# Two attentions and a mixture of experts on one core: query and key columns of the next iteration turned by VectorE, GpSimd and DMA instead of TensorE, with other places in the order

## The chip, the cores and the metric

The kernel runs on 1 core of one Trainium2 chip. The metric is the device time of the one launch in microseconds (us). A profiled execution also has a span, from its first to its last instruction; the time of the same execution is a little longer than its span.

## What is computed

The input `x` holds 2 sequences of 1024 tokens with 128 features. After a layer norm, two branches are added to `x`:

```
x = L0_attn_x;  xn = _layernorm(x)
x = x + attn(xn) + ffn(xn)
attn: 16 heads of 8; q and k scaled to length 1; softmax over all keys (called "cosine" here)
ffn:  y = xn + causal_attention(rmsnorm(xn) * g1) @ wo   # rotary q, k; 16 query heads, 4 key heads
      y = y + moe(rmsnorm(y) * g2)                       # 4 experts, the best 2, hidden size 384
```

So each sequence has 16 cosine heads with all 1024x1024 scores and 16 causal heads with half of them.

## The kernel before

Five instruction streams are written out by hand, one function per engine in `build`; they meet in semaphores (`wait_ge`, `then_inc`). There is a start (norm, projections, rotation; up to about 53 us), a loop over 8 iterations (2 sequences x 4 groups of 4 heads), and a tail (experts). The change is in the loop.

**One iteration** has 52 steps (`ALL_STEPS`): 32 cosine steps, then 20 causal steps. In `score_step` TensorE writes the scores of two or four heads for 128 keys and up to 512 queries into two banks of PSUM; ScalarE takes the exponential of a step in one instruction (L773) into `probs`. Two cosine steps, or one or two causal ones, make a unit, whose product with the values, `value_unit` (L1382), TensorE makes some steps later, at the steps listed in `UNIT_STEPS` (a number of 52 or more lies in the next iteration). VectorE turns and normalises the sums after the last unit of a half (`transpose_sums`, `normalise`). GpSimd zeroes the triangle of each diagonal unit (L649) and pads the values of the next iteration.

**Jobs.** Causal scores need the row maximum first. It comes from 18 "max" jobs an iteration: TensorE fills two banks with scores (`fill_banks`, L1300), VectorE reduces them (`empty_max`, L935 and L939). A "neg_max" job turns the maxima on TensorE (L1330); SyncE then lays them out as two rows of `q_causal_t` with four DMAs (L503), and the first causal step, step 32, waits for these (`neg_max_laid`). The places of the jobs are hand-written tables: a pair (step, 0 or 1) within the iteration, 1 meaning behind that step's value units; a negative step lies in the iteration before.

**Columns for the next iteration.** `parts_cos` and `parts_rope` hold queries and keys with tokens on partitions (each number split in a rounded half and a rest). The scores need them with features on partitions. For that there are two "cos" and two "rope" jobs an iteration. Each is four 128x128 transposes on TensorE (`fill_banks`, L1316 and L1320) into one bank, and one VectorE copy with rounding (`empty_banks`, L996) to `parts_t`. Then SyncE lays the rows out: `lay_out_rope` (14 DMAs) for the causal heads, `lay_out_cos` (20 DMAs) for the cosine heads, all through `copy_rows` (L437). The first max job of an iteration waits for the first (`rope_laid`), step 0 for the second (`cos_laid`). Iteration 0 gets its columns in the start.

**SyncE's queue** is in order. In iteration `it` it has: `lay_out_rope(it+1)`; in iteration 4 also 16 DMAs of finished attention, in iteration 5 the three DMAs of the expert weights; then the four of the maxima; `lay_out_cos(it+1)`; and in iterations 3 and 7 again 16 of attention (`move_attention`, L480).

**Banks.** A planner at build time (`_take`) gives each step two and each job one or two of seven PSUM banks, those free longest by its table of steps. From that come the waits of TensorE: a step whose banks were last used two steps ago waits for that exponential, one with banks from further back lets TensorE run further ahead.

## Time and profile before

| | us |
|---|---|
| three runs | 639.13, 640.70, 643.86; median 640.7 |
| the profiled execution: its time | 640.34 |
| its span | 638.6 |
| start, up to the first score step | 52.8 |
| loop, to the last score step | 437.8 (52.8 to 490.6) |
| from there to the end | 148.0 |

Rows of the profile name an instruction by engine and line, with what it writes and reads. "busy" is the time in which an engine executed. "[... <- X]" is the idle time before an instruction and what ended it. In the rows of windows the stretch stands first, then its length, the busy times of TensorE, its weight loads, VectorE, ScalarE and GpSimd (instructions in brackets), the granted TensorE clock as a share of 2.4 GHz, the share of DMA and GB/s. Iterations are told by the first TensorE instruction of step 0: iteration 3 from 226.7 to 278.8 us, and so on.

### The profile page before, as it was taken

The page shows a single profiled execution, that of the slowest core. Times are in us where ns is not written, and L with a number is a line of the kernel's source. Part 1 is how long each engine was busy: PE and PEld are TensorE (multiplying, and loading weights), DVE is VectorE, ACT ScalarE, POOL GpSimd, SP SyncE. Part 2 cuts the span into 40 slices and gives each one's busy share as a digit, 9 for nine tenths or more (in the row PEclk, how much of TensorE's full clock was granted, in tenths as well). Part 3 has the DMA queues.
Part 4 walks back from the last instruction along what each step waited for, and adds up shares of the span by engine and source line. Part 5 has one row for each costly group of instructions (what it writes and reads, how often), then busy time and mean ns, then how long its engine had stood idle before and what let it go on. Part 6 is the DMA issues. An engine that isn't in the chain of part 4 may idle for free.

```text
span 638.6 us, 11779 instructions
## 1 busy us (share of the span) xinstructions
PE 595.2 (93%) x4094; PEld 276.3 (43%) x4094; DVE 379.1 (59%) x1094; ACT 456.6 (71%) x531; POOL 106.3 (17%) x257
## 2 busy tenths in 40 slices
PE   6879978999999999999999999999897999999996
PEld 5655323333433333343343343334332566666664
DVE  5799787556477467657646746646631384543433
ACT  1549767898998998999999899898878533422221
POOL 5387002100400210210240030021012210000000
PEclk8989999999999999999999999999999899999999
DMA  4003113212221330442326223030002100000000
GB/s 93 1 1 51 20 31 58 36 27 42 34 47 19 51 50 4 73 65 48 58 31 179 36 34 51 12 60 1 1 8 40 24 1 17 1 16 1 17 1 16
DMA packets 35304, 21.63 MB, mean 34 GB/s; under 512 B 24496, under 2 KB 31920, under 8 KB 35248
## 3 DMA queue, kind: packets, MB, share of 16 engines
q1 hardware_dynamic: 32848, 20.60, 18.4%
q8 instruction: 34, 0.56, 0.4%
q10 hardware_dynamic: 2400, 0.30, 0.3%
q14 instruction: 22, 0.18, 0.1%
HBM read 3.84 MB, written 1.05 MB: 8 GB/s over the span
## 4 chain that ended last, share of the span: by engine, by line
PE 72%; ACT 13%; DVE 10%; issue 4%; DMA 1%; SPq 0%; DVEq 0%; ACTq 0%
PE ps L1382 26%; PE ps L1363 18%; ACT probs L773 12%; PE ps L1469 7%; PE ps L1454 6%; PE ps L1455 6%; PE ps L1300 5%; DVE masked_scores L935 1%; PE ps L1316 1%; DVE parts_cos L923 1%; PE ps L1320 1%; DVE parts_rope L917 1%; DVE xn L873 1%; DVE probs L1236 1%; DMA x_tok<-in_x 1%
## 5 line engine op out<-in xcount | busy, mean ns | idle before, releaser
L773 ACT ACTIVATE probs<-ps 128x1024 f32<-128x1024 f32 (+2 forms) x416 | 384.9, 993 | 51.7 <-PE ps L1363 47.2
L935 DVE CUSTOM_DVE_ANT_0 masked_scores<-ps,mask_q 128x384 bf16<-128x384 f32 (+3 forms) x256 | 111.6, 487 | 41.6 <-PE ps L1300 41.2
L1382 PE MATMUL ps<-probs,v_cos_pad 128*32 128x512 f32 x1024 | 134.7, 604 | 0.3
L1363 PE MATMUL ps<-q_cos_t,k_cos_t 64*128 64x512 f32 x512 | 113.7, 462 | 4.7 <-ACT probs L773 2.3
L649 POOL TENSOR_SCALAR_AFFINE_SELECT probs<-probs 128x512 f32<-128x512 f32 x64 | 40.3, 641 | 375.1 <-ACT probs L773 375.1
L939 DVE TENSOR_REDUCE neg_piece<-ps 128x1 f32<-128x512 f32 x128 | 82.3, 685 | 33.8 <-PE ps L1300 33.6
L1363 PEld LDWEIGHTS ps<-q_cos_t,k_cos_t 64*128 64x128 f32 x512 | 47.3, 184 | 109.8 <-ACT probs L773 96.3
L820 ACT ACTIVATE probs<-ps 128x512 f32<-128x512 f32 x48 | 28.6, 596 | 82.2 <-PE ps L1455 74.6
L1382 PE MATMUL ps<-probs,v_causal_pad 128*32 128x512 f32 (+3 forms) x768 | 76.8, 494 | 0.3
L1236 DVE TENSOR_TENSOR probs<-probs,ps 128x512 f32<-128x512 f32 x48 | 33.0, 687 | 65.0 <-ACT probs L820 60.5
L1363 PE MATMUL ps<-q_causal_t,k_causal_t 64*128 64x512 f32 (+3 forms) x384 | 64.0, 399 | 7.2 <-ACT probs L773 4.9
L1300 PE MATMUL ps<-k_causal_t,q_causal_t 33*128 33x512 f32 (+3 forms) x384 | 62.8, 362 | 8.4 <-ACT probs L773 4.5
L1363 PEld LDWEIGHTS ps<-q_causal_t,k_causal_t 64*128 64x128 f32 x384 | 31.9, 184 | 65.1 <-ACT probs L773 59.5
L1454 PE MATMUL ps<-probs,parts_cos 128*128 128x512 f32 x96 | 50.4, 607 | 0.2
L1455 PE MATMUL ps<-probs,parts_cos 128*128 128x512 f32 x96 | 49.4, 596 | 0.0
L1469 PEld LDWEIGHTS ps<-parts_rope,probs 128*128 128x128 f32 x384 | 44.6, 192 | 10.0 <-DVE probs L1236 9.5
L1469 PE MATMUL ps<-parts_rope,probs 128*128 128x128 f32 x384 | 45.8, 276 | 1.8 <-DVE probs L1236 1.7
L1300 PEld LDWEIGHTS ps<-k_causal_t,q_causal_t 33*128 33x128 f32 x384 | 35.1, 186 | 23.7 <-ACT probs L773 20.5
L1042 DVE STREAM_TRANSPOSE sums_q<-ps 128x512 f32<-128x512 f32 x32 | 22.9, 716 | 32.7 <-PE ps L1382 31.8
L1382 PEld LDWEIGHTS ps<-probs,v_cos_pad 128*32 128x32 f32 x1024 | 21.4, 108 | 36.1 <-issue 30.8
L1382 PEld LDWEIGHTS ps<-probs,v_causal_pad 128*32 128x32 f32 x768 | 18.1, 108 | 25.8 <-issue 18.0
L1455 PEld LDWEIGHTS ps<-probs,parts_cos 128*128 128x128 f32 x96 | 18.5, 193 | 23.5 <-issue 23.5
(150 smaller groups left out, 426.0 us busy)
## 6 DMA issues: line engine op xcount, KB each, us to landing
...
parts_cos<-in_w SPq DMA_DIRECT2D x2, 768.0 KB, 5.5
x_tok<-in_x SPq DMA_DIRECT2D x4, 256.0 KB, 4.3
...
```

The source lines that it names most:

```text
L649: pool.affine_select(out=triangle, in_=triangle, compare_op=ALU.is_ge, fill=0.0, base=0, pattern=[[0, GROUP], [1, P]], channel_multiplier= ...
L773: act.activation(step_probs(n), step_scores(n), ACT.Exp).then_inc(probs_ready, 1)
L820: act.activation(gated[k % 2], ps[:, k % 2, :], ACT.Silu).then_inc(experts_done["silus"], 1)
L935: ins = dve.tensor_tensor_reduce(out=masked_scores[:, head % 2, at:at + keys], in0=scores, in1=mask_q[:, BANK - keys:BANK], scale=-1.0, sc ...
L939: ins = dve.tensor_reduce(to, scores, AX.X, ALU.max, negate=True)
L1236: dve.tensor_tensor(hidden[e % 2][:, h, :], gated[k % 2], ps[:, 2 + k % 2, :], ALU.mult)\
L1300: ins = pe.matmul(aux(m + i)[:, at - keys:at], rounded(q_causal_t[it % 2][rows, pair, t * P:(t + 1) * P]), rounded(k_causal_t[it % 2][rows ...
L1363: ins = pe.matmul(slot(n)[:, i, at:at + width], rounded(keys[:, j * P:(j + 1) * P]), rounded(queries[:, q0:q0 + width]), start=True, stop= ...
L1382: ins = pe.matmul(acc[32 * h:32 * h + 32, lo:], v, unit_probs(n)[:, h, lo:], start=j == 0, stop=True, skip_group_check=True)
L1454: pe.matmul(ps[:, k % 2, :], w_1[:, e, h * P:(h + 1) * P], tokens, start=True, stop=True)
L1455: pe.matmul(ps[:, 2 + k % 2, :], w_3[:, e, h * P:(h + 1) * P], tokens, start=True, stop=True)\
L1469: ins = pe.matmul(ps[:, 4 + e % 2, t * DIM:(t + 1) * DIM], hidden[e % 2][:, h, t * P:(t + 1) * P], w_2[:, e * HT + h, :], start=h == 0, st ...
```

## The change

For iterations 1 to 7, TensorE's cos and rope jobs and their bank are gone. At the places of these jobs VectorE transposes the columns in blocks of 32x32 from SBUF into a new tile `turned` (one instruction of 128x512 for a cos job, four of 128x96 for a rope job; `parts_rope` gets 16 columns at its end, since three blocks of 32 are wider than the 80 columns of a group). GpSimd copies `turned` with rounding to `parts_t` (`round_columns`, at the head of its iteration, so behind the masks of the iteration before). SyncE stores the blocks with four DMAs a kind to DRAM (`store_rows`), where they become rows, and the layouts read these rows instead of `parts_t`. `turned` is one buffer: each transpose waits for the rounding of the one before. `lay_out_rope(0)` stays as it was.

```diff
+UNIT_STEPS = (4, 6, 9, 10, 12, 14, 16, 18, 20, 22, 24, 26, 28, 30, 32, 34, 36, 39, 41, 42, 44, 46, 47, 50, 51, 53, 55, 55)
...
-ROPE_PLACES, COS_PLACES = ((-13, 1), (-3, 0)), ((-5, 0), (25, 1))
+ROPE_PLACES, COS_PLACES = ((-2, 1), (2, 1)), ((7, 1), (11, 0))
...
+ATTENTION_PLACES, OUTPUT_PLACES = ((34, 0), (38, 1)), ((42, 1), (52, 0))
...
 def _add_job(n):
     step, place, (kind, it, a) = JOBS[n]
     FIRST_FILL.append(len(FILL_BANK))
+    if kind in ("cos", "rope") and it:
+        return
...
+ROPE_BLOCKS = 3
+STORED = 16 * 4
...
+            def store_rows(signal, kind, it, blocks):
+
+                to = rows_of[kind][it % 2].rearrange("(k c) (t b r) -> b c t k r", c=32, b=4, r=32)
+                of = parts_t[kind][:, 0:SEQ_TILES * blocks * 32].rearrange("p (t k r) -> p t k r", k=blocks, r=32)
+                for b in range(4):
+                    sp.dma_start(to[b, :, :, 0:blocks, :], of[b * 32:(b + 1) * 32, :, :, :]).then_inc(signal, 16)
...
             def lay_out_cos(it):
-                sp.wait_ge(aux_read, fills_through("cos", it, 1))
+                sp.wait_ge(cos_stored, it * STORED)
...
+            def store_rope(it):
+                sp.wait_ge(columns_rounded, 4 * it - 2)
+                if it >= 2:
+                    sp.wait_ge(rope_laid[it % 2], it // 2 * LAID["rope"])
+                store_rows(rope_stored, "rope", it, ROPE_BLOCKS)
...
             for it in range(ITERS):
                 if it < ITERS - 1:
+                    store_rope(it + 1)
                     lay_out_rope(it + 1)
+                    store_cos(it + 1)
                 if it == GROUPS:
                     sp.wait_ge(attention_normalised, 4 * GROUPS)
...
+            def round_columns(it):
+                for kind, a in (("rope", 0), ("rope", 1), ("cos", 0), ("cos", 1)):
...
+                    pool.wait_ge(columns_turned, TURNED_AT[kind, it, a] + 1)
+                    pool.tensor_copy(rounded(parts_t[kind][:, a * width:(a + 1) * width]), turned[:, 0:width])\
+                        .then_inc(columns_rounded, 1)
...
+            def turn_columns(kind, it, a):
...
+                if n:
+                    dve.wait_ge(columns_rounded, n)
+                if kind == "cos":
+                    of = parts_cos[:, :].rearrange("p (t g c) -> p t g c", t=TILES, g=GROUPS)[:, tile:tile + CT, g, :]
+                    dve.transpose(turned[:, :].rearrange("p (t c) -> p t c", t=CT), of).then_inc(columns_turned, 1)
+                    return
...
+                for t in range(CT):
+                    at = (tile + t) * ROPE_HEADS * HALF_COLS + g * ROPE_GROUP_COLS
+                    ins = dve.transpose(turned[:, t * width:(t + 1) * width], parts_rope_padded[:, at:at + width])
```

All other places are new too. Iterations 0, 1 and 7 have tables of their own for the units, and 0, 1 and 7 for the max jobs. Counted by the iteration in which they run, the max jobs were 28, 15, 18, 18, 18, 18, 18, 11 and are 31, 14, 18, 18, 18, 18, 19, 8. In iterations 2 to 5 the cosine steps held 15 max jobs and hold 12, and the causal steps held 3 and hold 6. The pairs of units at one step (22, 22; 42, 42; 44, 44) are drawn apart; 55, 55 stays. In iteration 7 the two jobs that turn the causal attention of sequence 0 ("att") and the two that multiply it with `wo` move from steps 3, 4, 28, 32 to 34, 38, 42, 52. Of the 52 steps of iteration 7, 48 took banks used two steps ago and 11 do; in iterations 3 to 5 it was 32 and is 24.

TensorE near the end of iteration 3 before; L1316 and L1320 are the cos and rope transposes, L1300 max jobs, L1363 scores, L1382 value units:

```order
L1363 MATMUL ps<-q_causal_t,k_causal_t 128x512 x4
L1382 MATMUL ps<-probs,v_causal_pad 32x512 x8
L1363 MATMUL ps<-q_causal_t,k_causal_t 128x512 x6
L1316 MATMUL ps<-ident,parts_cos 128x128 x4
L1382 MATMUL ps<-probs,v_causal_pad 32x512 x4
L1363 MATMUL ps<-q_causal_t,k_causal_t 128x384 x4
L1320 MATMUL ps<-ident,parts_rope 80x128 x4
```

The same place now (L1374 max jobs, L1434 scores, L1453 value units):

```order
L1453 MATMUL ps<-probs,v_causal_pad 32x512 x4
L1434 MATMUL ps<-q_causal_t,k_causal_t 128x512 x4
L1374 MATMUL ps<-k_causal_t,q_causal_t 128x128 x2
L1374 MATMUL ps<-k_causal_t,q_causal_t 128x384 x2
L1453 MATMUL ps<-probs,v_causal_pad 32x512 x4
L1434 MATMUL ps<-q_causal_t,k_causal_t 128x512 x2
L1453 MATMUL ps<-probs,v_causal_pad 32x512 x4
L1434 MATMUL ps<-q_causal_t,k_causal_t 128x384 x4
```

The transposes are gone, a max job stands where they stood, and the double unit (x8) is two single ones.

SyncE's queue in iteration 4 before, from the last layout of rope rows to the maxima:

```order
L437 DMA q_causal_t<-parts_t_rope 16x1024 x8
L480 DMA att_causal<-parts_cos 32x8x32 [waits attention_normalised]
L480 DMA att_causal<-parts_cos 32x8x32 x15
L503 DMA q_causal_t<-neg_max_t 2x8x128 [waits aux_read]
L503 DMA q_causal_t<-neg_max_t 2x8x128 x3
```

And now, from the head of the iteration:

```order
L470 DMA rows_of_rope<-parts_t_rope 256x3x32 [waits rope_laid1,columns_rounded]
L470 DMA rows_of_rope<-parts_t_rope 256x3x32 x3
L452 DMA k_causal_t<-rows_of_rope 16x1024 [waits scores_ready,rope_stored]
...
L452 DMA q_causal_t<-rows_of_rope 16x1024 x8
L470 DMA rows_of_cos<-parts_t_cos 256x4x32 [waits cos_laid1,columns_rounded]
L470 DMA rows_of_cos<-parts_t_cos 256x4x32 x3
L519 DMA att_causal<-parts_cos 32x8x32 [waits attention_normalised]
L519 DMA att_causal<-parts_cos 32x8x32 x15
L544 DMA q_causal_t<-neg_max_t 2x8x128 [waits aux_read]
L544 DMA q_causal_t<-neg_max_t 2x8x128 x3
```

Eight stores and a wait for the landing of the first four now stand ahead of the attention and of the maxima.

## Rows read from the trace of the kernel before

**Rows 1.** The page: span, and shares of the chain of waits.
```profile
span 638.6 us, 11779 instructions
...
PE 72%; ACT 13%; DVE 10%; issue 4%; DMA 1%; SPq 0%; DVEq 0%; ACTq 0%
```
**Rows 2.** Windows, iterations 0, 3, 6, 7: us, busy PE, PEld, DVE, ACT, POOL
```profile
52.80:122.50 69.70, 60.85 (x452) 26.17 (x451) 53.91 (x140) 51.12 (x56) 13.18 (x26) 1.00 0.23 37
...
226.70:278.80 52.10, 51.07 (x407) 19.48 (x403) 32.72 (x101) 48.02 (x53) 7.14 (x25) 1.00 0.29 46
...
383.00:434.90 51.90, 50.06 (x393) 18.48 (x389) 30.87 (x98) 48.18 (x53) 7.43 (x25) 1.00 0.24 38
434.90:490.60 55.70, 50.43 (x389) 19.25 (x385) 26.65 (x91) 46.90 (x50) 4.04 (x8) 1.00 0.07 12
```
**Rows 3.** Timeline of ScalarE, iteration 3 (start us, us).
```profile
251.45 3.83 ACT L773 ACTIVATE probs<-ps 128x1024 f32<-128x1024 f32 x4 [0.99 <-PE ps L1363]
...
265.74 11.43 ACT L773 ACTIVATE probs<-ps 128x512 f32<-128x512 f32 x13 [0.35 <-PE ps L1363]
```
**Rows 4.** Timeline of TensorE, iteration 3.
```profile
250.90 0.98 PE L1363 MATMUL ps<-q_cos_t,k_cos_t 64*128 64x512 f32 x6
...
253.06 0.66 PE L1316 MATMUL ps<-ident,parts_cos 128*128 128x128 f32 x4
253.65 0.50 PE L1363 MATMUL ps<-q_cos_t,k_cos_t 64*128 64x512 f32 x2
...
259.85 0.44 PE L1363 MATMUL ps<-q_causal_t,k_causal_t 64*128 64x512 f32 x2
...
277.29 0.40 PE L1300 MATMUL ps<-k_causal_t,q_causal_t 33*128 33x512 f32 x2
277.52 0.34 PE L1363 MATMUL ps<-q_causal_t,k_causal_t 64*128 64x128 f32 x4
```
**Rows 5.** Groups by line with shapes: busy us, mean ns.
```profile
L1042 DVE STREAM_TRANSPOSE sums_q<-ps 128x512 f32<-128x512 f32 x32 | 22.9, 716 | 32.7 <-PE ps L1382 31.8
...
L996 DVE CAST parts_t_cos<-ps 128x512 fp32r<-128x512 f32 x14 | 9.7, 692 | 26.5 <-PE ps L1316 26.5
...
L636 POOL CAST q_cos_t<-rest_of_q 128x2048 fp32r<-128x2048 f32 x1 | 3.0, 2967 | 0.0
```
**Rows 6.** Windows: the two parts of iteration 0.
```profile
61.10:94.90 33.80, 28.67 (x206) 10.66 (x206) 27.19 (x88) 23.56 (x25) 0.00 (x0) 1.00 0.15 24
94.90:122.50 27.60, 24.79 (x195) 10.12 (x195) 18.84 (x44) 19.70 (x23) 6.03 (x22) 1.00 0.25 41
```
**Rows 7.** Timeline of SyncE's queue, iteration 4.
```profile
279.41 3.92 SPq L437 DMA_DIRECT2D k_causal_t<-parts_t_rope  x6
283.37 4.95 SPq L437 DMA_DIRECT2D q_causal_t<-parts_t_rope  x8
288.37 11.42 SPq L480 DMA_DIRECT2D att_causal<-parts_cos  x16
304.65 2.65 SPq L503 DMA_DIRECT2D q_causal_t<-neg_max_t  x4
```
**Rows 8.** Timeline of GpSimd at the start of iteration 4.
```profile
278.64 1.23 POOL L649 TENSOR_SCALAR_AFFINE_SELECT probs<-probs 128x512 f32<-128x512 f32 x2 [0.77 <-ACT probs L773]
```
**Rows 9.** Chain of waits around 97 us, iteration 0.
```profile
97.73 1.91 DMA q_causal_t<-neg_max_t
```
**Rows 10.** DMA view, 290 to 299 us: packets, MB, share of 16 engines.
```profile
q1 hardware_dynamic: 3274, 0.39, 28.2%
```
**Rows 11.** DMA view, 340 to 351 us; KB each, us to landing.
```profile
q1 hardware_dynamic: 2672, 2.49, 79.4%
...
parts_rope<-in_w SPq DMA_DIRECT2D x1, 768.0 KB, 9.1
```
**Rows 12.** DMA view, 600 to 638 us.
```profile
q1 hardware_dynamic: 1056, 0.52, 4.9%
...
out_dram<-x_tok SPq DMA_DIRECT2D x2, 256.0 KB, 2.3
```

112 lines of the change are left out of this document (72 added, 40 removed).

## The prediction

> **What bounds the kernel now.** I read the page first, then windows cut at the iterations, then the timelines of ScalarE and TensorE in one iteration, then SyncE's queue and the DMA views. The chain of waits runs 72% through TensorE and 13% through ScalarE [rows 1]; the reader is to see that the bound is an engine, not a transfer (DMA has 1%). The windows say how near the second engine is [rows 2]: iteration 3 takes 52.1 us, TensorE is busy for 51.07, ScalarE for 48.02, VectorE for 32.7 and GpSimd for 7.1, at a granted clock of 1.00 (the 2.4 GHz level). So if TensorE had nothing else to do, an iteration would still take 48.0 us: 4.1 us is all that there is to gain in one. ScalarE's gaps stand where TensorE is crowded: 0.99 us behind the double value unit (249 to 251 us), but none in 11.43 us of exponentials near the end of the iteration [rows 3]. Iteration 0 takes 69.7 us and iteration 7 55.7, though neither has more exponentials. In iteration 0 VectorE is busy 27.19 of 33.8 us in the first part, where it empties 18 max jobs, and TensorE and ScalarE wait on one another for the rest [rows 6]. In iteration 7 TensorE is busy for 50.4 and ScalarE for 46.9 of 55.7 [rows 2]: neither is full.
>
> **Part 1: the transposes leave TensorE.** A cos job takes from 253.06 to 253.65 us, 0.59 us of TensorE's order [rows 4]; I take the same for a rope job. 28 jobs go, 16.5 us of TensorE's time. 7 of them ran in iteration 0, 4 in each of iterations 1 to 5, 1 in iteration 6. VectorE's copies go too, 0.69 us each [rows 5].
>
> *Iterations 1 to 5.* TensorE's part would fall from 52.1 to 52.1 - 4 x 0.59 = 49.7 us, ScalarE's stays at 48.0. Two streams this close don't run without gaps. Bounds: 48.0 (all gaps gone) and 52.1 (as now). I take 50.0: of ScalarE's 4.1 us of gaps 2.1 go. The cosine steps lose 1 cos job and 3 max jobs; a max job costs from 277.29 to 277.52, 0.23 us [rows 4], so 0.59 + 0.7 = 1.3 us of work goes where ScalarE had its gaps; the double unit behind which it lost 0.99 us is drawn apart, which I count as 0.8. The causal steps get the three max jobs back, but lose three transposes. 5 x 2.1 = 10.5 us.
>
> *Iteration 6.* From 51.9 to 50.2, by the same places: 1.7 us.
>
> *Iteration 0.* 7 jobs of 0.59 us go, 3 max jobs of 0.23 come: TensorE has 3.4 us less. VectorE gets 3 max jobs, each about 1.4 us (two reductions of a bank, as long as a copy of one, 0.69 us [rows 5]), 4 us more, most of it in the part where it is busy for only 18.84 of 27.6 us [rows 6]. In the first part it has 6.6 us of idle time in 33.8, and the new places set the max jobs closer there. Bounds: 0 and 7 us gained. I take 3.5.
>
> *Iteration 7.* It had nearly all its steps on banks used two steps before, so that TensorE could be only one exponential ahead; now most have one bank pair more. It has three max jobs less, and one `wo` job goes behind the last step. Floor 48.0, now 55.7. I take 5.0 gained in the loop and 1.0 lost behind it, where the `wo` product (about 1.1 us, eight multiplications in place of four) stands ahead of the last value units. Bounds: 0 and 7; value 4.0.
>
> **Part 2: what VectorE and GpSimd get.** The transposes of 32x32 from SBUF are not in this trace; the nearest row is the one of sums, 128x512 from PSUM, 716 ns [rows 5]. So a cos job costs about 0.72 us, where the copy cost 0.69. A rope job is four of 128x96, at least 4 x 0.13 by the columns and at most 4 x 0.72; I take 1.0 us in all. VectorE gets 0.7 us more an iteration and is 63% busy: nothing. GpSimd's nearest row is a cast of 2048 columns, 2967 ns, 1.45 ns a column [rows 5]: 0.56 us for 384, 0.74 for 512, so 2.6 us an iteration beside 7.1 busy of 52. Hidden, as far as the columns come in time.
>
> **Part 3: do they come in time?** I count from step 0 of an iteration. GpSimd ends its last masks at 279.87, 1.1 us after step 0 [rows 8], and only then rounds the first rope half (to 1.7). The second transpose waits for that (`turned` is one buffer; VectorE has the next max job queued behind, which TensorE fills only at step 4): to 2.7, rounded at 3.5. SyncE stores from 3.6 on. Its issues take 0.62 us (8 in 4.95) to 0.71 (16 in 11.42) [rows 7]; I take 0.65. A store has 768 packets of 128 bytes for rope, 1024 for cos; over 16 engines that is 48 and 64, and for the four stores 192 and 256. Packets of 128 bytes from SBUF to SBUF take 0.282 x 16 x 9 us / 3274 = 12.4 ns here [rows 10]: 2.5 and 3.3 us, under the issue. The last store starts at 5.6 and, with the 2.3 us to landing of the stores of the output to DRAM [rows 12], is there at 7.9. Layout: 14 DMAs, 3.92 + 4.95 = 8.9 us [rows 7], to 16.8; the last starts at 16.2 and lands 1.91 us later [rows 9], at 18.1. The first max job now stands at step 23. That step was at 250.90, 24.2 us after step 0 [rows 4], and comes at about 23.5 now: 5.4 us to spare. The cos stores follow to 19.4 us, before the maxima (step 23), and the cosine layout has until step 52.
>
> *Iteration 4 is the exception.* There the 16 DMAs of attention (11.42 us [rows 7]) now stand behind the cos stores: 19.4 to 30.8 us. The maxima, behind them, take 2.65 us; the last starts at 32.8 and lands at 34.7. Step 32 was at 259.85, 33.2 us after step 0 [rows 4]; less 1.3 us it is due at 31.9. Before, the attention was issued by 299.8 and the maxima, at 304.65, waited only for themselves. TensorE is in order, nothing passes the waiting step: +2.8 us, with ends 0 and 10.
>
> *Iteration 5.* The last of the three DMAs of expert weights took 9.1 us to land [rows 11]. It is now issued at about 21 us instead of 10, and the maxima queue up behind it on the same engines: landed at 30 to 32 us, against 31.9. I take +0.5, with ends 0 and 3.
>
> A rule speaks against the stores. The Trainium skill, in "DMA: Bandwidth & Descriptors", section "Specifications", says that transfers want 512 bytes or more each for full rate and that below it the engine reads, modifies and writes. In the trace packets of 128 bytes between SBUF and SBUF show no such price (12.4 ns); none goes to DRAM there, so no row tests the rule. By it the second rival below would hold, and the sum would be the 660 us worked out there.
>
> **The sum**, against the profiled execution (640.34 us; span 638.6; the median of the three runs, 640.7, is the same within 0.1%): -3.5 - 10.5 - 1.7 - 4.0 + 2.8 + 0.5 = -16.4, so 624 us.
>
> **Rivals.**
> *1. The work goes, the time doesn't (640 us).* Iteration 6 has no rope jobs and one cos job: three jobs, 1.8 us of TensorE, less than iteration 3. It takes 51.9 us against 52.1 [rows 2]. At that rate, 0.2 us for three jobs, iterations 1 to 5 gain 1.4 us, iterations 0 and 7 perhaps 2, and iterations 4 and 5 lose 3.3. Against it: those three jobs stood in the stretch in which ScalarE ran without a gap [rows 3], so their going could bring nothing; the new tables thin out the other stretch.
> *2. Small packets to DRAM are dear (660 us, slower).* The place is the ring of the 16 DMA engines. The output's 512-byte packets to DRAM took 0.049 x 16 x 38 / 1056 = 28 ns [rows 12], the weights' of mostly 1536 bytes 0.794 x 16 x 11 / 2672 = 52 ns [rows 11]. At 52 ns for 128 bytes the rope stores take 10.0 us, the layout starts at 15.6 and lands at 25.8, 2.3 us late, five times: 11.5. The cos stores (13.3 us) then end at 38.5 and the maxima behind them land at 39, against 34.2, in four iterations: 19. Iteration 4 loses 5.5 more. Together 36 on 624. It costs nothing up to about 36 ns a packet and eats the gain from about 44. Against it: 12.4 ns for the same size within SBUF.
> *3. Issue grows with packets (649 us).* If all of 0.61 us for 256 packets were for packets, a rope store would take 1.8 us and a cos store 2.4; the rope layout would still land at 21.7, but the maxima would be 2.4 us late in four iterations and 13.6 in iteration 4, and iteration 5 some 5 late. About 25 on 624. Against it: issues of 16 packets or fewer (0.62 us) and of 256 (0.71) differ by 0.09 us [rows 7].
> *4. The max jobs of iteration 0, close together, keep TensorE on VectorE (631 us)*: 3.5 not gained, 3.5 lost, if VectorE's part fills up.
>
> **How the numbers follow.** Forecast 624 us: 0.63. Rival 1: 0.15. Rival 2: 0.07. Rival 3: 0.05. Rival 4: 0.10. A measurement of this kernel can tell about 1% (6.4 us) from no change. Under 634.3 are the forecast and rival 4 (0.73, with a little from rival 1's better side, 0.02): faster 0.75. Within 1%: most of rival 1 and the mild forms of rivals 2 and 3: 0.15. Slower: 0.10. The forecast's own range is 615 to 633 (0.8 us either way in each of iterations 1 to 6, 3 either way in 0 and 7 together). Low end 612; the high end takes in rival 1: 643.
>
> **What would show it.** Right: iterations 2 and 3 at 50 us with ScalarE's gaps at 2 us, the wait at step 32 of iteration 4 for the maxima (2 to 4 us) and none elsewhere, stores landed 8 us after step 0, packets of 128 bytes under 20 ns. Wrong: iterations still at 52 (rival 1), a wait of the first max job for the rope rows or of step 32 in every iteration (rivals 2 and 3), iteration 0 at 70 us or more (rival 4), or iterations under 49.3.

## The result, and the profile after

The changed kernel takes 639.45 us (median of 20 runs, 631.56 to 643.83), the kernel before 640.77 (median of 20, 639.09 to 644.88). The ratio is 0.994, with a 95% interval of 0.9917 to 0.9963: some 4 us faster by the ratio, 1.3 us by the medians, within 1% either way. The two differ because the ratio leaves out the six slower runs of the changed kernel (641.04 us and more); over all runs the means are 639.2 and 641.5, a ratio of 0.996. The forecast was 624. The outer range (612 to 643) holds the time, the forecast's own (615 to 633) does not, and the gain of over 1% that was thought likeliest did not come.

The profiled execution (634.63 us) was one of the three quickest of the 20: its mean granted clock is 0.986, that of 17 of the runs 0.968 to 0.980. So the changed kernel and the kernel before were each profiled a second time (the experiments e13 and e14 below). The table cuts the four profiles, and two later ones (e9 and e10), at TensorE's first scores of each iteration and at its last scores ("tail" is from there to the end). The start ends between 51.1 and 54.3 us in the profiles of this case, whatever the kernel, so totals blur by up to 3 us where iterations do not.

| us | before | again | after | again | half a step | all five |
|---|---|---|---|---|---|---|
| ahead of it. 0 | 52.8 | 51.6 | 51.7 | 54.2 | 52.9 | 51.7 |
| iteration 0 | 69.65 | 69.63 | 65.09 | 70.97 | 70.76 | 69.34 |
| 1 | 52.05 | 52.07 | 53.03 | 53.09 | 51.12 | 51.10 |
| 2 | 52.14 | 52.16 | 52.55 | 52.55 | 50.73 | 50.80 |
| 3 | 52.11 | 52.10 | 50.79 | 50.77 | 50.79 | 50.75 |
| 4 | 52.11 | 52.10 | 54.96 | 52.86 | 53.78 | 50.86 |
| 5 | 52.11 | 52.09 | 53.78 | 53.70 | 53.65 | 50.79 |
| 6 | 51.91 | 51.93 | 51.50 | 51.50 | 51.50 | 51.49 |
| 7 | 55.27 | 55.30 | 47.14 | 47.13 | 47.11 | 48.41 |
| tail | 148.4 | 148.5 | 152.4 | 152.0 | 152.1 | 148.5 |

The forecast meant 66.2 us for iteration 0 and 50.0 to 50.2 for a plain iteration from 1 to 6. Only iteration 7 is clearly shorter than was meant; iteration 0 is in one of the two profiles; iteration 3 is 0.8 us longer. Iterations 1, 2, 4 and 5, and the tail, have each a loss of their own. The windows of the first profile after (us; busy PE, PEld, DVE, ACT, POOL; granted clock, DMA share, GB/s), beside [rows 2]:

```profile
51.67:116.76 65.09, 57.97 (x432) 24.39 (x431) 56.28 (x166) 51.53 (x56) 15.40 (x31) 1.00 0.26 54
222.34:273.13 50.79, 49.49 (x390) 18.02 (x386) 32.34 (x106) 47.81 (x53) 9.35 (x29) 1.00 0.33 67
273.13:328.09 54.96, 50.98 (x389) 18.44 (x385) 32.44 (x106) 47.91 (x53) 9.37 (x29) 0.97 0.31 61
328.09:381.87 53.78, 50.92 (x389) 18.52 (x385) 32.31 (x106) 47.81 (x53) 12.11 (x33) 0.97 0.40 97
433.37:480.51 47.14, 46.17 (x366) 16.88 (x362) 20.37 (x69) 45.33 (x51) 4.26 (x7) 1.00 0.08 13
```

The page of this profile, beside [rows 1]: SyncE's queue is new in the chain of waits.

```profile
span 632.9 us, 11695 instructions
...
PE 67%; ACT 11%; DVE 11%; issue 5%; SPq 4%; DMA 1%; POOL 0%; DVEq 0%; ACTq 0%; POOLq 0%
```

TensorE's work in iteration 3 fell by 1.6 us, and its time by 1.3. Iterations 4 and 5 have the same work as 3 (ScalarE 47.8 in each), and take 4.2 and 3.0 us more, with a clock of 0.97 over the whole of them (TensorE is busy for 1.4 to 1.5 us longer with the same work).

Iteration 4: SyncE's queue, then TensorE at step 32, then the window behind it.

```profile
288.56 2.95 SPq L470 DMA_DIRECT2D rows_of_cos<-parts_t_cos  x4
291.56 11.78 SPq L519 DMA_DIRECT2D att_causal<-parts_cos  x16
303.38 2.65 SPq L544 DMA_DIRECT2D q_causal_t<-neg_max_t  x4
```
```profile
304.05 0.39 PE L1374 MATMUL ps<-k_causal_t,q_causal_t 33*128 33x512 f32 x2
307.39 0.51 PE L1434 MATMUL ps<-q_causal_t,k_causal_t 64*128 64x512 f32 x2 [2.95 <-DMA q_causal_t<-neg_max_t]
```
```profile
308.00:312.00 4.00, 4.00 (x22) 1.03 (x14) 1.29 (x2) 2.75 (x3) 0.64 (x1) 0.57 0.52 131
```

The cosine rows' stores, then the attention, then the maxima, as forecast, and TensorE waits for the maxima for 2.95 us. What the forecast lacks is the last row: behind the wait the granted clock is 0.57, most of the stretch at the lower of the two levels.

Iteration 5: GpSimd, VectorE, TensorE.

```profile
329.18 2.80 POOL L680 TENSOR_TENSOR x_tok<-x_tok,parts_rope 128x256 f32<-128x256 f32 x4
331.91 0.52 POOL L671 CAST parts_t_rope<-turned 128x384 fp32r<-128x384 f32 x1
```
```profile
332.46 0.76 DVE L1058 STREAM_TRANSPOSE turned<-parts_rope 128x96 f32<-128x96 f32 x4 [1.97 <-POOL parts_t_rope L671]
333.15 0.67 DVE L1115 STREAM_TRANSPOSE sums_q<-ps 128x512 f32<-128x512 f32 x1
```
```profile
333.92 1.07 PE L1453 MATMUL ps<-probs,v_cos_pad 128*32 128x512 f32 x8 [1.77 <-ACT probs L832]
```

The profile names ScalarE as TensorE's releaser, but the exponentials that this unit reads, of steps 0 and 1, were done 3 us before (the two end at 330.6 us). The chain as I read it, which e2 tests: GpSimd adds the cosine attention of the first sequence ahead of its rounding; VectorE's second transpose waits for the rounding, as `turned` is one buffer; behind it in VectorE's order stands the transpose of the sums, and the next value unit of TensorE waits for that one.

The tail: TensorE's first transposes for the experts, VectorE and GpSimd beside them.

```profile
487.31 0.63 PE L1518 MATMUL ps<-ident,parts_cos 128*128 128x128 f32 x4 [2.74 <-DVE parts_cos L1037]
490.16 1.11 PE L1518 MATMUL ps<-ident,parts_cos 128*128 128x128 f32 x4 [2.23 <-DVE parts_cos L1037]
```
```profile
482.31 0.69 DVE L1077 TENSOR_TENSOR xn<-xn,ps 128x512 f32<-128x512 f32 x1 [5.85 <-PE ps L1398]
487.36 1.07 DVE L1010 TENSOR_TENSOR parts_cos<-sums_q,recip 128x128 f32<-128x128 f32 x1
```
```profile
486.69 2.87 POOL L721 TENSOR_TENSOR x_tok<-x_tok,xn 128x512 f32<-128x512 f32 x2
```

VectorE gets the `wo` product of step 52 only 1.8 us after the last scores (at 480.51) and has its sum of squares still to do. The first transposes start 6.8 us after the last scores (5.7 in the kernel before, 490.18 to 495.84), the second wait for 2.23 us more (0.62 before).

The new operations themselves cost what was counted or less (groups by line: busy us, mean ns):

```profile
L1058 DVE STREAM_TRANSPOSE turned<-parts_rope 128x96 f32<-128x96 f32 x56 | 10.5, 244 | 2.0 <-POOL parts_t_rope L671 2.0
L1051 DVE STREAM_TRANSPOSE turned<-parts_cos 128x512 f32<-128x512 f32 x14 | 9.9, 705 | 0.0
L671 POOL CAST parts_t_cos<-turned 128x512 fp32r<-128x512 f32 x14 | 8.6, 617 | 63.8 <-DVE turned L1051 63.8
L671 POOL CAST parts_t_rope<-turned 128x384 fp32r<-128x384 f32 x14 | 7.1, 509 | 16.4 <-DVE turned L1058 16.4
```

And iteration 0 as it usually is: windows of the second profile after, and of the kernel before, from 62 to 76 us.

```profile
62.00:76.00 14.00, 11.00 (x46) 3.89 (x42) 10.60 (x23) 8.66 (x10) 1.01 (x2) 0.63 0.25 46
```
```profile
62.00:76.00 14.00, 13.35 (x96) 4.89 (x90) 11.23 (x18) 10.62 (x11) 0.00 (x0) 1.00 0.02 4
```

TensorE issued 46 multiplications there at a clock of 0.63, 96 at 1.00 before (and 86 at 1.00 in the first profile of the changed kernel). The whole of iteration 0 in the second profile after:

```profile
54.22:125.19 70.97, 62.97 (x433) 25.98 (x433) 56.36 (x165) 51.56 (x56) 14.12 (x31) 0.90 0.24 49
```

Beside the first profile (57.97 us busy at 1.00) TensorE is busy for 5.0 us longer with the same work, out of 5.9 us that the iteration is longer.

### The profile page after: what moved, and what is told of

It is laid out like the page before. It is cut to its first block, busy times and chain, and to the rows that moved or that the text cites. A ratio compares the mean times of both kernels' runs of the same rounds, so it can differ in the third digit from the quotient of the medians.

```text
span 632.9 us, 11695 instructions
## 1 busy us (share of the span) xinstructions
PE 586.3 (93%) x3982; PEld 267.5 (42%) x3982; DVE 379.7 (60%) x1136; ACT 455.9 (72%) x531; POOL 121.4 (19%) x286
## 4 chain that ended last, share of the span: by engine, by line
PE 67%; ACT 11%; DVE 11%; issue 5%; SPq 4%; DMA 1%; POOL 0%; DVEq 0%; ACTq 0%; POOLq 0%
PE ps L1453 25%; PE ps L1434 17%; ACT probs L832 10%; PE ps L1540 7%; PE ps L1525 6%; PE ps L1526 6%; PE ps L1374 5%; SPq L519 2%; SPq L452 1%; DVE xn L932 1%; DVE parts_cos L982 1%; DVE parts_rope L976 1%; DVE masked_scores L994 1%; SPq L470 1%; DVE probs L1309 1%
## 5 line engine op out<-in xcount | busy, mean ns | idle before, releaser
L1453 PE MATMUL ps<-probs,v_cos_pad 128*32 128x512 f32 x1024 | 137.3, 611 | 3.8 <-ACT probs L832 2.1
L1434 PE MATMUL ps<-q_cos_t,k_cos_t 64*128 64x512 f32 x512 | 111.6, 463 | 6.5 <-ACT probs L832 3.1
L1434 PEld LDWEIGHTS ps<-q_cos_t,k_cos_t 64*128 64x128 f32 x512 | 46.4, 185 | 118.4 <-ACT probs L832 103.5
L1453 PE MATMUL ps<-probs,v_causal_pad 128*32 128x512 f32 (+3 forms) x768 | 79.5, 496 | 0.5 <-POOL probs L708 0.2
L1434 PE MATMUL ps<-q_causal_t,k_causal_t 64*128 64x512 f32 (+3 forms) x384 | 66.0, 402 | 7.6 <-DMA q_causal_t<-neg_max_t 2.9
L1309 DVE TENSOR_TENSOR probs<-probs,ps 128x512 f32<-128x512 f32 x48 | 32.9, 686 | 66.2 <-ACT probs L879 61.8
L1374 PE MATMUL ps<-k_causal_t,q_causal_t 33*128 33x512 f32 (+3 forms) x384 | 63.3, 364 | 5.0 <-ACT probs L832 2.1
L1434 PEld LDWEIGHTS ps<-q_causal_t,k_causal_t 64*128 64x128 f32 x384 | 32.3, 185 | 73.4 <-ACT probs L832 60.8
L1525 PE MATMUL ps<-probs,parts_cos 128*128 128x512 f32 x96 | 51.1, 615 | 0.2
L1374 PEld LDWEIGHTS ps<-k_causal_t,q_causal_t 33*128 33x128 f32 x384 | 37.3, 187 | 19.6 <-ACT probs L832 12.0
L1453 PEld LDWEIGHTS ps<-probs,v_cos_pad 128*32 128x32 f32 x1024 | 21.0, 108 | 41.5 <-issue 31.1
L1453 PEld LDWEIGHTS ps<-probs,v_causal_pad 128*32 128x32 f32 x768 | 16.4, 108 | 23.1 <-issue 18.2
```

The costliest lines, as they stand in the source:

```text
L1309: dve.tensor_tensor(hidden[e % 2][:, h, :], gated[k % 2], ps[:, 2 + k % 2, :], ALU.mult)\
L1374: ins = pe.matmul(aux(m + i)[:, at - keys:at], rounded(q_causal_t[it % 2][rows, pair, t * P:(t + 1) * P]), rounded(k_causal_t[it % 2][rows ...
L1434: ins = pe.matmul(slot(n)[:, i, at:at + width], rounded(keys[:, j * P:(j + 1) * P]), rounded(queries[:, q0:q0 + width]), start=True, stop= ...
L1453: ins = pe.matmul(acc[32 * h:32 * h + 32, lo:], v, unit_probs(n)[:, h, lo:], start=j == 0, stop=True, skip_group_check=True)
L1525: pe.matmul(ps[:, k % 2, :], w_1[:, e, h * P:(h + 1) * P], tokens, start=True, stop=True)
```

## The experiments

The theory after the first profile: the steps do gain, and the gain is lost in places that the change also touched: the maxima behind the attention (iteration 4), GpSimd's order (5), the last `wo` job (tail), and the clock that falls behind waits. Rivals: something else holds those iterations, or the clock is chance. All ratios are to the kernel before, timed beside it; a single profile stands behind each time of an iteration.

**e1: the maxima ahead of the attention, iteration 4.**

```diff
                 if it < ITERS - 1:
                     lay_out_cos(it + 1)
+                if it == GROUPS:
+                    sp.wait_ge(attention_normalised, 4 * GROUPS)
+                    move_attention(causal_by_token[0], ...)
```
The same lines are gone from behind `store_cos`.

> Only the order on SyncE's queue in iteration 4: the 16 transfers of causal attention are issued behind the four of the maxima and the cosine layout, not ahead of them. Theory A (the gain was lost in places, and this is one): the 2.95 us wait of TensorE at step 32 of iteration 4 goes, the clock there stays at 1.00, iteration 4 falls from 54.96 to 51 to 52 us, and the ratio to the kernel before from 0.994 to 0.987 to 0.989. Rival B (the iteration is held by something else, so a wait taken away comes back at the next thing that is late): iteration 4 stays over 53.5 us, ratio 0.992 to 0.995. Rival C (time follows the clock that the chip grants at random): iteration 4 falls, but the total differs from the changed kernel's by less than its own spread.

Iteration 4 took 50.85 us, its wait was down to 0.36 us (as in iteration 3) and its clock 1.00, so theory A holds for the iteration: the wait of 2.95 us had cost 4.1. The ratio, 0.9898 [0.986, 0.9936], lies a little above A's band, and its interval overlaps that of the changed kernel, so it does not shut out rival C by itself.

What the wait costs depends on the clock behind it. In two other executions with the old order TensorE waited alike at step 32, 2.37 us in the second profile of the changed kernel and 2.41 in e11; iteration 4 of each:

```profile
281.60:334.46 52.86, 49.56 (x391) 18.12 (x387) 32.44 (x106) 47.93 (x53) 9.33 (x29) 1.00 0.31 64
```
```profile
277.17:331.57 54.40, 51.00 (x390) 18.47 (x386) 32.46 (x106) 47.91 (x53) 9.32 (x29) 0.97 0.30 62
```

With the clock at 1.00 the wait cost its own length less the 0.36 us (2.0 against 50.85); with 0.97 it cost 1.5 us more, nearly all of it TensorE's busy time.

**e2: rounding first, iteration 5.** `add_cosine(0)` stands behind `round_columns(6)`.

```diff
                     round_columns(it + 1)
+                if it == GROUPS + 1:
+                    add_cosine(0)
...
-                if g == 0 and b:
-                    add_cosine(0)
```

> Only the order on GpSimd: the addition of cosine attention of the first sequence (4 instructions, 2.80 us, now ahead of the roundings of iteration 5) stands behind them. Theory A: VectorE's transpose in iteration 5 no longer waits 1.97 us for GpSimd, TensorE no longer idles 1.77 us at step 4, iteration 5 falls from 53.78 to 51 to 52 us, ratio 0.989 to 0.991. Rival B: iteration 5 stays over 53 us, because the idle time was ScalarE's or the banks'; ratio 0.993 to 0.995.

Iteration 5 took 50.80 us (53.78), so the chain is as read. The old order costs 3.0 us with the clock at 0.97, and 1.4 to 1.5 with it at 1.00: in e1, which keeps the order, iteration 5 took 52.26. The ratio, 0.995 [0.9918, 0.9983], does not show the gain and lies in rival B's band; 2 to 3 us are within its interval.

**e3: the second `wo` job at step 46.**

```diff
-ATTENTION_PLACES, OUTPUT_PLACES = ((34, 0), (38, 1)), ((42, 1), (52, 0))
+ATTENTION_PLACES, OUTPUT_PLACES = ((34, 0), (38, 1)), ((42, 1), (46, 1))
```

> Only the place of the second job of the output projection in iteration 7: step 46 in place of 52, as VectorE then has its sums of squares behind it when the last step ends. Theory A: from the last step's scores to the first transposes of the experts it takes 5 us or less (6.8 in the changed kernel, 5.7 before), the tail falls from 152.4 to 149 to 150.5, while iteration 7 gains at most 1 us for the four extra matmuls and VectorE work among its steps; ratio 0.989 to 0.992. Rival B: the tail is held by the last unit's sums and attention and the clock, not by this job; the tail stays over 151.5 and the ratio at 0.993 to 0.996.

The tail fell to 148.5 us, with 5.7 us ahead of the first transposes, as before; iteration 7 rose by 1.3. Net 2.6 us in the profile. The tail fell by more than theory A had, but the way to the first transposes stayed over its 5 us, iteration 7 lost more than its 1 us, and the ratio, 0.9941 [0.9912, 0.9971], lies in rival B's band and is not told apart from the changed kernel's.

**e4: all three.**

> The three edits together. Theory A: their gains add up (about 3.5, 2.3 and 2 us), so the span falls by 7 to 9 us against the changed kernel, ratio 0.980 to 0.984. Rival B (losses move on to the next late thing): under half of it is kept, ratio 0.988 or more. Rival C (the clock): with fewer waits the clock stays high more often, and the sum is larger than that of the three alone; ratio under 0.980.

Ratio 0.9872 [0.9839, 0.9906], median 632.3: 7.1 us under the changed kernel's median. That is about what the three places give against the second profile of the changed kernel (2.0 in iteration 4, 2.0 in 5, 2.3 in iteration 7 and the tail), so the gains add up; the ratio lies between A's band, which had been reckoned from the quick first profile, and B's. Iteration 5 took 51.69 us here, not 50.80. With GpSimd's wait gone, TensorE waited at its step 32 for the maxima behind the experts' weights:

```profile
363.07 0.50 PE L1434 MATMUL ps<-q_causal_t,k_causal_t 64*128 64x512 f32 x2 [1.29 <-DMA q_causal_t<-neg_max_t]
```

In e2, e6, e10 and e18, with the same order, that wait was 0.36 us. In all four of these profiles (e1 to e4) iteration 0 took 72.2 us, not 65.1. That was the largest loss, and the theory had not named its place.

**e5: iteration 0's tables of before, the rest new.** 

```diff
 OWN_UNIT_STEPS = {
-    0: (5, 10, 10, 13, 14, 15, 16, 17, 18, 21, ...
+    0: (6, 7, 9, 11, 13, 16, 18, 20, 22, 22, ...
...
 OWN_MAX_PLACES = {
-    0: ((6, 0), (7, 1), (9, 1), (10, 0), (10, 0), (10, 1), (11, 0), ...
+    0: ((6, 0), (7, 0), (8, 0), (10, 0), (11, 0), (13, 0), (14, 0), ...
...
-NEG_MAX_PLACE, OWN_NEG_MAX_PLACES = (23, 0), {0: (27, 0), ...
+NEG_MAX_PLACE, OWN_NEG_MAX_PLACES = (23, 0), {0: (29, 0), ...
```

> The changed kernel with, in iteration 0 alone, the places of before for the attention units, the maxima and their turning; the new route of columns stays, and iterations 1 to 7 keep their new tables. In four profiles of kernels that share the changed kernel's iteration 0 it took 72.2 us at a clock of 0.5 between 64 and 80 us, against 65.1 in the profiled execution of the changed kernel and 69.7 before at 1.00. Theory A (the new places of iteration 0 leave TensorE with waits at steps 5 to 10 after which its clock falls): iteration 0 takes 68.5 to 70 us at 1.00 throughout, the mean clock of the runs is 0.985 or more, ratio 0.990 to 0.993. Rival B (the clock falls for lack of the 16 transposes, or by chance, whatever the places): iteration 0 is over 71 us with the clock at 0.5 there, clocks of the runs at 0.97 to 0.98, ratio 0.994 to 0.999.

Ratio 0.9947 [0.9914, 0.998]. Iteration 0 took 73.85 us, with a granted clock of 0.61 from 84 to 88 us: the old places do not hold the clock either, against A. But iterations 1 and 2, whose tables had not changed, took 51.11 and 50.77 us in place of 53.03 and 52.55. What the planner hands out does carry over: 38 of the 52 steps of iteration 1 and 25 of iteration 2 got other banks, those of the later iterations the same. In the changed kernel 26 and 34 steps of iterations 1 and 2 took banks used two steps before, here 20 and 24; in iterations 3 to 5 it is 24 in both kernels.

**e6: idle products in iteration 0, on top of e4.**

```diff
-    0: (5, 10, 10, 13, ...
+    0: (7, 10, 10, 13, ...
...
                 if 2 <= n <= 4:
                     warm_up(WARM_UP, SUMS_BANK)
+                elif 5 <= n <= 7:
+                    warm_up(WARM_UP // 2, SUMS_BANK)
```

> The kernel with the three edits (maxima first, rounding first, output early), and in iteration 0 three idle products of TensorE ahead of each of steps 5, 6 and 7, its first attention unit at step 7 in place of 5, as its bank takes the products till then. Theory A (TensorE's waits at steps 5 to 10 bring its clock down, and this costs 7 us in most executions): the clock is 1.00 to 80 us, iteration 0 takes 65 to 67.5 us in place of 72.2, the median of the runs falls by 4 to 6 us against the kernel with the three edits, ratio 0.978 to 0.982. Rival B (three short stretches of products do not hold the clock, as waits at steps 9 to 12 are as long): iteration 0 stays over 70.5 us and the ratio at 0.985 to 0.990, the added products adding up to 1 us.

Iteration 0 took 67.9 us at 1.00 in its profile; ratio 0.9815 [0.9775, 0.9855], clocks of the runs 0.980 to 0.991. The ratio is in A's band; iteration 0 is just over A's 67.5 us, and the median (630.15) fell by only 2.2 us against e4, where A had 4 to 6.

**e7 and e8: places and route apart.** e7 is the kernel before with all new places, column jobs too; e8 the changed kernel with the old places of units, maxima, turning and the last iteration's jobs:

```diff
-UNIT_STEPS = (4, 6, 9, 10, 12, 14, 16, ...
+UNIT_STEPS = (6, 7, 9, 11, 13, 16, 18, ...
...
-MAX_PLACES = ((-29, 0), (-27, 1), (-21, 1), (-19, 0), ...
+MAX_PLACES = ((-26, 0), (-25, 1), (-22, 0), (-21, 0), ...
...
-ATTENTION_PLACES, OUTPUT_PLACES = ((34, 0), (38, 1)), ((42, 1), (52, 0))
+ATTENTION_PLACES, OUTPUT_PLACES = ((3, 0), (4, 0)), ((28, 0), (32, 0))
```

> The kernel before (TensorE transposes the columns into banks, VectorE copies and rounds them, the layouts read SBUF) with all places of the changed kernel. Theory A (the gain of the steps is in the removed work: four banks' turns of some 0.7 us on VectorE and 0.23 to 0.59 us on TensorE in each iteration): iterations 3 and 6 take 51.5 to 53 us against 50.8 and 51.5 in the changed kernel, ratio 0.995 to 1.010. Rival B (the gain is in the new places, and the route by DRAM gives nothing): iterations 3 and 7 are within 0.3 us of the changed kernel's 50.8 and 47.1, ratio 0.990 to 0.995.

> The changed kernel's route of columns with the places of before for units, maxima, their turning and the last iteration's jobs; the columns' own places are the new ones. Theory A (most of the gain of an iteration needs the new places, as the old ones keep gaps where the columns' jobs stood): iterations 2 to 6 take 51.5 to 52.1 us, iteration 7 54 to 55, iteration 0 68.5 to 70 at a clock of 1.00, ratio 0.994 to 1.000. Rival B (the removed work alone shortens each iteration): iterations 3 to 6 take 50.3 to 51.2 us where nothing waits for a transfer, ratio under 0.992.

e7: ratio 1.0237 [1.0192, 1.0283], iterations 2 to 5 at 54.7 us, iteration 7 at 47.5. e8: 1.0041 [1.0011, 1.0072], iterations 1 and 2 at 51.5, iteration 7 at 54.9. Against the steady 52.1 us the route alone takes off 0.6 in iterations 1 and 2 and 0.4 in 5 and 6, the places alone add 2.6, and both together take off 1.3. The route's iteration 3 took 52.8, 0.7 us more than before; the planner gave it other banks than iterations 4 to 6, and TensorE waited there for banks. Iteration 4 took 55.9, with a wait of 2.78 us for the maxima. The 8 us of iteration 7 come from its places alone. Both ratios lie beyond both of their expectations: e7's banks are planned with the column jobs in them, at places made for a kernel without them, and e8 has losses in iterations 0 (70.7 us at a clock of 0.95), 3 and 4.

**e9: the turning of iteration 0's maxima half a step later.** No work is added or removed; from iteration 1 on the planner's banks come out exactly as in e5.

```diff
-NEG_MAX_PLACE, OWN_NEG_MAX_PLACES = (23, 0), {0: (27, 0), ...
+NEG_MAX_PLACE, OWN_NEG_MAX_PLACES = (23, 0), {0: (27, 1), ...
```

> The changed kernel with one number changed: in iteration 0 the turning of the maxima stands half a step later (27 and a half in place of 27). It does no more and no less work, but the planner then hands out the banks of iterations 1 and 2 as it does in the kernel with the first tables of before, where they took 51.11 and 50.77 us against 53.03 and 52.55. Theory A (iterations 1 and 2 lose 3.5 us to the planner's banks, which the row of one bank's turn carries on into them): iteration 1 takes 51.0 to 51.3, iteration 2 50.7 to 50.9, ratio 0.987 to 0.991. Rival B (it was the other places of iteration 0 that made them short, or first layouts that land late): they keep 52.5 us or more, ratio 0.993 to 0.996.

Iterations 1 and 2: 51.12 and 50.73 us, ratio 0.989 [0.9843, 0.9936]. Theory A holds; the same two times come back in every later kernel with this edit (51.1 and 50.7 to 50.8 in e10, e15, e17 and e18). The same stretch of TensorE, iteration 1, two rows each of the changed kernel and of e9:

```profile
119.78 0.64 PE L1453 MATMUL ps<-probs,v_causal_pad 128*32 128x256 f32 x8
121.36 0.50 PE L1434 MATMUL ps<-q_cos_t,k_cos_t 64*128 64x512 f32 x2 [0.94 <-DVE neg_piece L994]
```
```profile
126.66 0.64 PE L1453 MATMUL ps<-probs,v_causal_pad 128*32 128x256 f32 x8
127.23 0.51 PE L1434 MATMUL ps<-q_cos_t,k_cos_t 64*128 64x512 f32 x2
```

The scores of this step were put on banks whose maxima VectorE had not yet read; in e9 they go to others.

**e10 and e11: all five edits; the idle products alone on the changed kernel.**

> All five edits: maxima first, rounding first, output early, the idle products in iteration 0, the turning of its maxima half a step later. Theory A (they add up): 3.5 us off the kernel with four of them, ratio 0.975 to 0.978, span of the profile 624 to 626, iterations 1 to 5 within 50.7 to 51.3. Rival B (a shorter stretch brings the clock down elsewhere, or a layout is late): ratio over 0.979.

> The changed kernel with the idle products of iteration 0 alone. In most executions its clock falls to 0.5 in iteration 0. Theory A (this is why the median of the runs is 5 us over the profiled execution): clock of the runs 0.980 to 0.988, where it was 0.970 to 0.978, ratio 0.987 to 0.990. Rival B (the fall comes at other places in these runs, as iterations 4 and 5): clocks stay under 0.98, ratio 0.993 to 0.996.

e10: 0.974 [0.97, 0.978], median 625.45, a little better than A's band, and every run under every run of the kernel before. e11: 0.9954 [0.9927, 0.998], clocks of 0.978 to 0.988 where the changed kernel had mostly 0.968 to 0.980, and the time unchanged (639.44). Of e11's theory A the clocks came, the time did not. In its profile iteration 0 took 69.6 us, 1.4 less than in e13, while iteration 4 lost 1.5 more to the clock (54.40 against 52.86). That the products take back what the clock gives, or that the clock falls elsewhere instead, are both possible; the runs do not tell.

**e12: every store made twice**, the second time to rows that nothing reads.

```diff
-STORED = 16 * 4
+STORED = 16 * 8
...
-                for b in range(4):
+                for n in range(8):
+                    b, to = n % 4, rows_of[kind][it % 2 + n // 4 * 2].rearrange(...)
                     sp.dma_start(to[b, ...], of[...]).then_inc(signal, 16)
```

> The changed kernel with each store of columns made twice, the second time to rows that nothing reads: 8 transfers of 1024 or 768 packets of 128 bytes in place of 4, each about 0.7 us to issue. Theory A (packets of 128 bytes to DRAM and their issue are hidden, as the layouts have over 10 us to spare): iterations 3 and 6 stay within 0.2 us of 50.8 and 51.5, only iteration 0 and the maxima of iteration 4 (behind 3 us more of issue) move, 0 to 2 us in all, ratio 0.993 to 0.998. Rival B (the bytes or the queue bound the loop): each iteration is 1 us or more longer, ratio over 1.003.

Ratio 1.0193 [1.0146, 1.024], far outside A's band. But iterations 1, 2, 3, 6 and 7 did not move (53.04, 52.58, 50.79, 51.50, 47.10), against B; iterations 4 and 5 took 62.45 and 61.01, and iteration 0 73.65. SyncE's queue in its iteration 4, and TensorE:

```profile
299.86 7.56 SPq L470 DMA_DIRECT2D rows_of_cos<-parts_t_cos  x8
307.46 11.12 SPq L519 DMA_DIRECT2D att_causal<-parts_cos  x16
318.63 2.64 SPq L544 DMA_DIRECT2D q_causal_t<-neg_max_t  x4
```
```profile
322.63 0.80 PE L1434 MATMUL ps<-q_causal_t,k_causal_t 64*128 64x512 f32 x2 [9.60 <-DMA q_causal_t<-neg_max_t]
```

**e16: the doubled stores with e1 and e2.**

> The changed kernel with every store made twice, and with maxima first and rounding first. Theory A (the stores' cost is only what stands behind them in the queue in iteration 4, and GpSimd's order in iteration 5): iterations 4 and 5, 62.45 and 61.01 us with doubled stores, return to 50.8 to 52.5, ratio 0.990 to 0.998. Rival B (the packets themselves slow the loop once attention's and the weights' bytes join them): they stay over 55 us, ratio over 1.005.

Iteration 4 was back at 50.79 us; iteration 5 took 58.60; ratio 1.001 [0.9977, 1.0042]. Neither band held. In iteration 5 the maxima stand behind the experts' weights:

```profile
355.64 0.86 SPq L535 DMA_DIRECT2D parts_cos<-in_w  x1
356.54 0.79 SPq L536 DMA_DIRECT2D parts_cos<-in_w  x1
357.37 0.51 SPq L537 DMA_DIRECT2D parts_rope<-in_w  x1
357.93 5.60 SPq L541 DMA_DIRECT2D q_causal_t<-neg_max_t  x4
```
```profile
368.12 0.79 PE L1434 MATMUL ps<-q_causal_t,k_causal_t 64*128 64x512 f32 x2 [5.88 <-DMA q_causal_t<-neg_max_t]
```

This is the mechanism that the forecast named for iteration 5. In the changed kernel it does not show: TensorE comes late to step 32 of iteration 5 anyway, 34.6 us after step 0 where it is 31.6 in e2. With that mended it shows now and then (1.29 us in e4, nothing in e2). So the stores cost nothing in an iteration where nothing behind them in the queue is due, and nearly all their issue time where something is: in iteration 4 doubling them added 7.5 us of issue (2.93 for the rope stores, 4.61 for the cos stores) and 6.65 us of wait.

The packets' own price, from the DMA views of iteration 3 of the changed kernel (222.34 to 273.13 us) and of e12 (230.93 to 281.72), 50.8 us each: packets, MB, share of 16 engines.

```profile
q1 hardware_dynamic: 12616, 3.31, 32.6%
```
```profile
q1 hardware_dynamic: 19912, 4.23, 43.2%
```

7296 packets more (7168 of them, of 128 bytes, are the doubled stores') took 0.106 x 16 x 50.8 = 86 us of engine time: 11.8 ns each.

**e13 and e14: both kernels again.**

> The changed kernel once more, for a second profile of the same code. If the half clock in iteration 0 is the usual case: iteration 0 takes 71.5 to 72.5 us, time 637 to 641. If it belongs to the edits: 65 to 66 us, time 631 to 635.

> The kernel before once more. Its runs list clocks of 0.988 to 0.995, so its iteration 0 is expected at 69.5 to 70 us and a clock of 1.00, as in its first profile; over 72 us would mean that both kernels lose there alike.

Iteration 0 took 70.97 us in the changed kernel (640.58 us in all), 69.63 in the kernel before, whose clock was 1.00 there in both profiles. The half clock in iteration 0 is the changed kernel's usual case.

**e15, e17 and e18.** e15 is all edits but the idle products, e18 is e10 again, and e17 is e15 with the maxima's jobs of iteration 0 spread:

```diff
-    0: ((6, 0), (7, 1), (9, 1), (10, 0), (10, 0), (10, 1), (11, 0), (13, 0), (14, 0), ...
+    0: ((6, 0), (7, 0), (8, 1), (10, 0), (11, 0), (12, 0), (13, 0), (14, 1), (15, 1), ...
```

> Maxima first, rounding first, output early, turning half a step later, without the idle products. Theory A (the products give back about what they take): ratio 0.974 to 0.979, within 0.003 of the kernel with all five, at a lower clock of the runs (0.98 against 0.991). Rival B (they gain 2 us or more): ratio 0.979 to 0.984.

> The four-edit kernel with the maxima's jobs of iteration 0 spread, one in each step from 6 to 25 (before: five of them within steps 9.5 to 11). Theory A (the clock falls after the waits that the bunch makes): iteration 0 takes 66 to 69.5 us at a clock of 0.95 or more, mean clock of the runs 0.988 or more, ratio 0.973 to 0.977. Rival B (VectorE's work in iteration 0 sets its length and TensorE waits wherever it stands): iteration 0 takes 70 us or more, ratio 0.978 to 0.985.

> The kernel with all five edits once more. If its first ratio (0.974) holds: 0.971 to 0.978 at clocks of 0.985 to 0.997. If its lead over the four edits was chance: 0.978 to 0.981.

e15: 0.9798 [0.9744, 0.9852], in B's band with an interval that spans both. e17: 0.9773 [0.9738, 0.9808], between its two bands; iteration 0 at 70.5 us, 1.4 less than in e15, and a clock of 0.93. The clock there fell after two waits of 0.4 us for ScalarE at 60.9 and 62.7 us, ahead of the place where the maxima were bunched, so the bunch is not needed to bring it down. The same two waits, at the same times, stand in the first profile of the changed kernel, whose clock stayed at 1.00. e18: 0.976 [0.9717, 0.9803], median 625.65, as in e10. The lead of the idle products over e15 (0.004 to 0.006) is within the intervals.

**The best kernel** is e10: 625.5 us twice over, 2.4 to 2.6% under the kernel before and 2.2% under the changed one (e17, 627.2 without idle products, is not told apart from it). Its page and two windows:

```profile
span 623.7 us, 11729 instructions
...
PE 75%; DVE 10%; ACT 9%; issue 4%; DMA 1%; POOL 0%; SPq 0%; DVEq 0%; ACTq 0%
```
```profile
51.66:121.00 69.34, 62.08 (x451) 27.08 (x451) 56.32 (x166) 51.69 (x56) 14.30 (x31) 0.98 0.24 50
...
273.65:324.51 50.86, 49.55 (x389) 18.07 (x386) 32.44 (x106) 47.80 (x53) 9.29 (x29) 1.00 0.32 66
```

SyncE's queue, 4% of the chain in the changed kernel, is gone from it.

## Why the prediction was wrong, step by step

The forecast summed to -16.4 us, and by the medians 1.3 us came. Three steps failed. The clock was taken as constant, so waits were priced at their own length and iteration 0 had no term for it. Iterations 1 to 5 were taken as alike, though the planner gives 1 and 2 other banks and GpSimd has other work ahead of its roundings in 5. And the gain of a plain iteration, 2.1 us, was over-sized: 1.3 came. Against the second profiles, the usual case, the misses are 4.8 us in iteration 0, 3.1, 2.5, 0.8, 0.1 and 3.2 in iterations 1 to 5, 1.3 in iteration 6 and -0.6 in iteration 7 and the tail: 15 us together, which is what separates -16.4 from -1.3. By the four profiles of the table:

- **Iterations 1 to 5, work removed: -2.1 each was forecast.** Iteration 3, the only one free of the losses below, gained 1.3: it takes 50.8, not the 50.0 that I took between 48.0 and 52.1, so less of ScalarE's idle time went than the half I gave it: 1.1 of 4.1 us. TensorE's part was over-sized too: four jobs at 0.59 us make 2.4, and its busy time fell by 1.6. The term was over-sized by 0.8 us, five times: 4 us. e9 and e10 show 50.7 to 51.1 for each of the five once the losses are mended.
- **Iterations 1 and 2: +1.0 and +0.4 in place of -2.1.** Here a step failed: "iterations 1 to 5" were taken as alike because their tables are nearly alike. The banks are planned in one pass over all steps, so the end of iteration 0 changes them; e9 shows that 3.7 us hung on half a step there.
- **Iteration 0: -3.5 forecast.** With the clock at 1.00 it was -4.6, so the work was sized right. Usually it is +1.1 (e9) to +2.5 (the profiles of e1 to e4 and e16), with the clock at its lower level for part of it. This is the largest single miss, 5 to 6 us, and the forecast had no term for it: it treated TensorE's waits as worth their own length. [Rows 6] gave the granted clock as 1.00 and I took it for a constant.
- **Iteration 4: wait forecast at 2.8 us, measured 2.95** (1.27 to 2.95 in the other profiles with this order and single stores). Right in mechanism and place. The step "nothing passes the waiting step: +2.8" was low where the clock falls behind it: e1 puts the price at 4.1 us in the first profile (wait 2.95), and at 2.0 in the second (wait 2.37), where the clock held. That the second profile's iteration 4 (+0.8 in all) comes out at the forecast's +0.7 is luck: the gain in it was 0.8 short and the wait 0.8 cheaper.
- **Iteration 5: +0.5 forecast for the weights, +1.6 measured for another reason.** Weights: nothing in the changed kernel (e4 and e16 show the mechanism, 1.29 and 5.88 us of wait, once the other loss is gone). GpSimd's order: 3.0 us (e2), half of it the clock's. Part 2 called GpSimd hidden by its busy share (2.6 us beside 7.1 of 52); I had looked for what stands ahead of the rounding in iteration 4 [rows 8] and not in 5.
- **Iteration 6: -1.7 forecast, -0.4 measured.** The route alone gives the same (e8: 51.45 us), so the new places add nothing there; why is open.
- **Iteration 7: -5 in the loop forecast, -8.1 measured**; from the places alone (e7). It ended at 47.1, under the floor of 48.0, which was iteration 3's: [rows 2] has ScalarE busy for only 46.9 us in iteration 7. **Tail: +1.0 forecast, +3.8 measured**: I counted the `wo` product on TensorE and not VectorE's sum of squares behind it, on which the experts' first transposes wait (e3). Together -4.0 forecast, -4.4 measured, by two errors that cancel.
- **Parts 2 and 3** held: VectorE's rope job took 4 x 0.244 = 0.98 us (1.0 counted), GpSimd's roundings 0.51 and 0.62 (0.56 and 0.74), no rope layout was late, the stores' issue began 3.7 us after step 0 (3.6 counted) and they had landed after 8.3 to 8.7 (7.9 counted), and they ran at 11.8 ns a packet (12.4 counted).
- **The range:** 0.8 us either way in six iterations and 3 in two others make 7.8, so 616 to 632, not 615 to 633; the time lies outside both.

**The rivals.** Rival 1 has the right number (640) for the wrong reason: the steady iterations do gain. Rival 2 is wrong by its packets' price: it needed more than 36 ns to cost anything, and 11.8 were found. Of the rule weighed there, of the Trainium skill ("DMA: Bandwidth & Descriptors", "Specifications"), that packets under 512 bytes miss the full rate, the numbers bear out: 128 bytes in 11.8 ns are 11 bytes a ns for each engine, against 1536 in 52 ns, or 29, for the weights [rows 11]. A further price of writing them to DRAM does not show: 11.8 ns against 12.4 within SBUF. Rival 3 is wrong: four stores were issued in 2.95 us. Rival 4's sign, an iteration 0 of 70 us or more, came; its cause, the bunched maxima, is at most a small part: spread out in e17 they left 70.5 us, and bunched in the first profile, at 1.00, they allowed 65.1.

**Open:** which of its short waits brings the clock down in iteration 0 of the changed kernel, and why the first profile, with the same two waits at 61 and 63 us as e17, escaped it. The kernel before has waits as long there (0.36 and 0.58 us for ScalarE at 60 us) at 1.00 in both profiles. Of the 5.9 us between 65.09 and 70.97, 5.0 are TensorE's longer busy time at the lower clock; the rest is not told apart. Why the wait at step 32 of iteration 4 varies from 1.27 to 2.95 us between executions of the same order is open too.
